# Splitting queries and keys at the end of the first stream's work, one phase ahead of their attention

## The chip, the cores and the metric

The kernel runs on one core of a Trainium2 chip, in one launch. Its time is the device time in microseconds; the median of three runs is 1272.2 us (1271.71 to 1273.64). The engines are PE (TensorE), DVE (VectorE), ACT (ScalarE) and POOL (GpSimd). SP issues all DMAs. Each engine takes its own instructions in order, and they wait for one another through semaphores that count.

## The reference, cut to what matters

Sixteen samples x of 256 tokens by 256 features pass through four blocks. All is float32.

```python
def reference(x, cond, adj, ...):
    x = L0(x, cond, ...)   # w = gelu(ln(cond) @ W1 + b1) @ W2 + b2, cut into a1, bb1, a2, bb2 of rank 8
                           # y = gelu((x @ a1) @ bb1.T);  x + (y @ a2) @ bb2.T
    x = L1(x, cond, adj, ...)
                           # self = [x, q] @ W_self + b; two graph attentions (adj and its transpose)
                           # of 256 tokens on the first 20, 16 heads; x + relu(self + both)
    x = L2(x, cond, ...)   # x + g1 * attention(mod(ln(x)));  x + g2 * mlp(mod(ln(x))), 16 heads, MLP of 1024
    x = L3(x, cond, ...)   # linear attention: softmax(q) over a head, softmax(k) over tokens,
                           # norm, modulation, silu, product with out_W; x + gate * y
    return x
```

The attention of L2 is over 256 by 256 tokens and 16 heads of 16 features:

```python
q, k, v = h @ Wq + bq, h @ Wk + bk, h @ Wv + bv
p = softmax(q @ k.T / sqrt(16));  o = (p @ v) @ Wo + bo
```

## The kernel before, in words

Three samples are in work at a time. F, the first stream, does L0 and L1 of a sample and, at its end, the norm, the modulation and the queries and keys of L2. A does the attention and MLP of L2 on the sample before it, L does L3 on the one before that. A phase is one step of all three: F on sample i+1, A on i, L on i-1. Sixteen samples give fourteen full phases, two with F (and A) at the start and two with A, L and L alone at the end.

The order inside a phase is written out by hand: for each engine a list of stages such as `F:low1 A:v L:n2`, the letter naming the part (N is the sample whose loads are issued next, G is F too, K stands for filler matmuls that run only in phases with one part, and M and T for set-up of modulations and ACT's function tables). `BEGIN` serves the first phases, `ORDER` the full ones, `END` the last two; `phase` and `run` read them. Each stage waits for counted steps of others (`progress`, `at`, `prev`).

The queries and keys are used in float32 accuracy with bfloat16 products. Each is split into three bfloat16 parts whose sum is the number: ACT copies q to the first part (`att_part_q`, c1q), DVE takes the rest (rq), ACT copies that (c2q), DVE subtracts for the third (`att_part_3q`, cq). For k the same: c1k, rk, c2k, ck. SP writes the parts to `scr` in DRAM (`fill_stack`, six DMAs) and gathers them from there into `stack`, one row block for each of six products of parts, in twenty DMAs, of which the first ten serve heads 0 to 7. The attention first forms the scores (`A:m0` to `m7`, two heads each), takes their maxima on DVE, turns these (`x0`, `x1`), and SP puts their negatives as two more rows in `stack` (`negmax`). A second pass of products (`e0` to `e7`) gives scores minus maxima, ACT takes the exponential, PE the product with the values (`p0` to `p3`).

In F, c1q, rq, c2q and c1k are made at the end of the phase; cq, rk, c2k and ck stand at the start of the next one, in A, and with them `A:stack` on SP. `d0` to `d4` are four filler matmuls each. Line 612 is the helper of all products; the names of tiles tell them apart: `SS<-stack` are scores, `FB<-xm_f,W` q and k of L2, `VB<-big_a,W` the second product of the MLP, `LB<-W,xm_l` queries of L3, `FB<-x_,mean_w` the stage `F:sum`, `FB<-x_,W` `F:self`. The tile `big_f` holds q, k and their rests.

Of the kernel before, what the change touches and what calls it, by code (L numbers as in the profile page):

```python
# [20 lines left out]
M = 20  # L21
# [68 lines left out]
        A:v K:b_low2 L:n2 K:b_n2 K:b_low3 K:b_low4 K:b_n2b L:n2b K:b_self K:b_lq L:lq A:d0 A:d1 A:m0 A:m1 A:m2 A:d2  # L90
        A:m3 A:d3 A:m4 A:d4 K:b_gq0 A:x0 A:m5 A:m6 A:m7 L:lk A:x1 K:b_lk K:b_gv K:b_s0 A:e0 A:e1 A:e2 A:e3 A:p0 A:e4
        A:e5 A:p1 K:b_lv A:e6 A:e7 A:p2 A:p3 A:ot L:lv A:yt A:wo L:lkt K:b_lkt A:n1 L:lqt K:b_s1 L:lc A:n1b K:b_lqt
        L:ly A:h0 A:h1 K:b_t0 K:b_lc K:b_t1 K:b_ly K:b_pv L:n3b K:b_n3b K:b_n0 K:b_lo K:b_n0b A:h2 A:h3 A:w2a0 A:w2a1
        L:lo A:w2b0 A:w2b1 K:b_q
    '''.split(),
    "DVE": '''
# [1454 lines left out]
```

## Time and profile before

| | before |
|---|---|
| median of three runs | 1272.2 us |
| profiled execution, its own time | 1273.01 us |
| its span, first to last instruction | 1271.3 us |
| mean granted TensorE clock | 0.991 of full |
| PE, DVE, ACT, POOL busy | 91%, 69%, 43%, 10% |
| DMA moved | 72.51 MB, 57 GB/s on the mean |

A row of the timeline gives start, duration, engine, line, operation, the tiles written and read, and in square brackets how long the engine was idle before it and who ended that. A matmul in float32 has two passes and counts as two (x8 for four). Rows of one kind in direct sequence are merged. The granted clock is a share of 2.4 GHz, whose half is the other level. SPq rows are issues of DMAs, not transfers.

### The profile page before, as it was taken

To read this page: it belongs to the slowest core of one execution; us is meant where nothing else is said; L and a number is where in the kernel's file an instruction comes from. 1 tells how busy PE (TensorE), PEld (TensorE's weight loads), DVE (VectorE), ACT (ScalarE), POOL (GpSimd) and SP (SyncE) were. 2 spreads that over 40 slices of the span, in tenths; PEclk is the share of its full clock that TensorE was granted. 3 is DMA by queue.
4 is the path that set the end of the run, shared out by engine and by line. 5 is a ranking of instruction groups with operands and counts; after the bars stand their busy time and mean duration, and the time that the engine had idled before them with its cause. 6 is when DMAs were issued, how large, how long until landed. Compare 5 with 4: busy or idle time off the path is not lost.

```text
span 1271.3 us, 20256 instructions
## 1 busy us (share of the span) xinstructions
PE 1152.5 (91%) x8070; PEld 881.6 (69%) x8070; DVE 871.9 (69%) x1744; ACT 550.5 (43%) x926; POOL 123.1 (10%) x213
## 2 busy tenths in 40 slices
PE   6887999899999999999999999999999999998788
PEld 2655767677677767767776767767676776777477
DVE  2558485886959586785958587695958678595433
ACT  2034435263553536254453526355453626445332
POOL 1010101010100101010010101010010101001000
PEclk9899999999999999999999999999999999999899
DMA  9512030403012030302103030302203030300200
GB/s 376 223 49 50 24 76 5 88 16 83 24 52 55 12 84 13 84 24 77 31 27 80 1 92 16 84 24 56 51 18 86 5 86 22 77 8 26 59 9 9
DMA packets 49074, 72.51 MB, mean 57 GB/s; under 512 B 8258, under 2 KB 37586, under 8 KB 48082
## 3 DMA queue, kind: packets, MB, share of 16 engines
q1 hardware_dynamic: 48980, 71.21, 20.1%
q8 instruction: 64, 1.05, 0.4%
q14 instruction: 30, 0.25, 0.1%
HBM read 54.12 MB, written 16.79 MB: 56 GB/s over the span
## 4 chain that ended last, share of the span: by engine, by line
PE 48%; DVE 30%; issue 11%; POOL 3%; ACT 3%; SPq 2%; DMA 1%; DVEq 0%; POOLq 0%; ACTq 0%
PE VB L612 13%; PE SS L612 12%; PE FB L612 12%; PE LB L612 6%; DVE mx_ L1368 6%; POOL PR L598 3%; SPq L478 2%; DVE bias L1224 1%; DVE cond_ L1220 1%; DMA stack<-scr 1%; PE FB L780 1%; PE LB L638 1%; DVE x_ L1331 1%; DVE graph L1221 1%; DVE S L1288 1%
## 5 line engine op out<-in xcount | busy, mean ns | idle before, releaser
L1063 ACT ACTIVATE probs<-SS 128x1024 f32<-128x1024 f32 x128 | 124.0, 1026 | 121.9 <-PE SS L612 121.9
L612 PE MATMUL SS<-stack 98*128 98x256 bf16 (+1 forms) x1024 | 149.0, 274 | 29.4 <-ACT probs L1063 16.0
L1368 DVE TENSOR_REDUCE mx_<-SS 128x4 f32<-128x1024 f32 x128 | 149.9, 1211 | 2.8 <-PE SS L612 1.5
L612 PEld LDWEIGHTS SS<-stack 98*128 98x128 bf16 (+1 forms) x1024 | 90.4, 98 | 81.8 <-ACT probs L1063 31.8
L612 PE MATMUL SS<-xm_a,W 128*128 128x256 f32 x512 | 117.3, 382 | 0.1
L612 PE MATMUL VB<-big_a,W 128*128 128x256 f32 x512 | 115.8, 379 | 0.0
L612 PEld LDWEIGHTS SS<-xm_a,W 128*128 128x128 f32 x512 | 94.7, 190 | 17.2 <-issue 5.4
L598 POOL TENSOR_TENSOR PR<-PR,ri_f 128x640 f32<-128x640 f32 x32 | 40.7, 1271 | 668.5 <-DVE ri_f L1299 668.5
L612 PEld LDWEIGHTS VB<-big_a,W 128*128 128x128 f32 x512 | 96.2, 190 | 12.5
L1455 DVE SCALAR_TENSOR_TENSOR sil_l<-sil_l,xm_l 128x512 f32<-128x512 f32 x16 | 11.1, 692 | 87.7 <-ACT sil_l L1104 87.7
L612 PE MATMUL VB<-probs,vp 128*32 128x256 f32 x1024 | 68.5, 385 | 1.9 <-ACT probs L1063 0.2
L612 PE MATMUL FB<-graph,W 128*128 128x256 f32 x256 | 62.0, 385 | 3.4 <-DVE graph L1244 3.0
L612 PE MATMUL LB<-W,xm_l 128*128 128x256 f32 x256 | 63.5, 392 | 1.1 <-ACT xm_l L1026 1.1
L1079 ACT ACTIVATE big_a<-SS,V 128x256 f32<-128x256 f32 x128 | 53.3, 469 | 23.7 <-PE SS L612 23.5
L612 PE MATMUL FB<-xm_f,W 128*128 128x256 f32 x256 | 57.9, 379 | 1.3 <-ACT xm_f L1026 1.3
L612 PEld LDWEIGHTS FB<-graph,W 128*128 128x128 f32 x256 | 46.0, 190 | 12.5 <-DVE graph L1244 7.1
L612 PEld LDWEIGHTS FB<-xm_f,W 128*128 128x128 f32 x256 | 48.6, 190 | 8.0 <-issue 1.5
L612 PEld LDWEIGHTS LB<-W,xm_l 128*128 128x128 f32 x256 | 47.1, 194 | 10.1 <-ACT xm_l L1026 4.5
L1004 ACT ACTIVATE kt<-FB 128x128 f32<-128x128 f32 x16 | 4.4, 277 | 101.6 <-PE FB L612 101.6
L612 PE MATMUL VB<-ident 128*128 128x256 bf16 x320 | 48.3, 274 | 0.0
L612 PEld LDWEIGHTS VB<-probs,vp 128*32 128x32 f32 x1024 | 26.7, 109 | 30.1 <-ACT probs L1063 12.5
L780 PE MATMUL FB<-ident,PR 128*128 128x128 f32 x256 | 34.0, 276 | 14.2 <-POOL PR L598 14.2
(225 smaller groups left out, 2220.6 us busy)
## 6 DMA issues: line engine op xcount, KB each, us to landing
stack<-scr SPq DMA_DIRECT2D x256, 64.0 KB, 3.1
scr<-part SPq DMA_DIRECT2D x96, 128.0 KB, 1.9
stack<-scr SPq DMA_DIRECT2D x64, 128.0 KB, 3.1
graph<-in_adj SPq DMA_DIRECT2D x16, 440.0 KB, 3.3
W<-in_low SPq DMA_DIRECT2D x2, 2048.0 KB, 19.4
x<-in_x SPq DMA_DIRECT2D x16, 256.0 KB, 2.8
W<-in_w SPq DMA_DIRECT2D x1, 4096.0 KB, 16.7
out_x<-lout SPq DMA_DIRECT2D x16, 256.0 KB, 2.0
```

What stands on the lines that cost most here:

```text
L478: sp.dma_start(stack[j * DH:(j + n) * DH, k, i * HALF:(i + 1) * HALF, :].rearrange("p h t -> p (h t)"), src).then_inc(stacked[i], 16)
L598: pool.tensor_tensor(PR[:, t, :, 0:M], PR[:, t, :, 0:M], ri_f[:, t, :].unsqueeze(2).to_broadcast([P, 2 * H, M]), ALU.mult)\
L612: return pe.matmul(out_, lhsT, rhs, start=start, stop=stop)
L638: last = pe.transpose(bank[:, c * T + t * P:c * T + (t + 1) * P], src[:, t, c * P:(c + 1) * P], ident[:, :])
L780: last = pe.transpose(FB[:, g // 4, g % 4 * P:(g % 4 + 1) * P], PR[:, t, 4 * g:4 * g + 4, :].rearrange("p h m -> p (h m)"), ident[:, :])
L1063: act.activation(probs[:, u % 4, :, :].rearrange("p a t -> p (a t)"), SS[:, u % 2, :], ACT.Exp)\
L1079: last = act.activation(hid[:, m, :], AB[(i + 2) % 4][:, k * T:(k + 1) * T], ACT.Gelu, bias=vec("mb1")[:, m:m + 1])
L1220: dve.tensor_reduce(flat[0], edges, AX, ALU.add).then_inc(*dve_adj.inc("cond"))
L1221: dve.tensor_tensor(weighted, edges, row("wl").unsqueeze(1).to_broadcast([P, TT * 2 * M, NL]), ALU.mult)\
L1224: dve.tensor_reduce(flat[2], weighted, AX, ALU.add).then_inc(*dve_adj.inc("vb"))
L1288: dve.tensor_tensor(scores, scores, heads(bias), ALU.add).then_inc(*dve_gat.inc(f"a{t}"))
L1368: dve.tensor_reduce(mx2[:, :, 2 * u:2 * u + 2].rearrange("p t k -> p k t"), SS[:, u % 2, :].rearrange("p (k t n) -> p k t n", k=2, t=TT), ...
```

## The change

`cq`, `rk`, `c2k`, `ck` and the whole of `fill_stack` become stages of F, written with the letter S, which runs on the same sample as F at the end of the phase. Their steps are counted in progress counters of their own, `act_split` and `dve_split`. Since they now run while the attention of the sample before may be unfinished, three kinds of waits are added: the writes to `scr` wait for the last sample's gathers, the first copy of q waits for the last sample's writes, and the modulation that makes `nf.xm` waits for PE's product with the values of the sample before.

All stage lists are also new. In `ORDER` the first scores stand before `F:sum`, `L:n2b` and `F:self`; `L:lq` follows `x0`; `F:gq1` and `F:gkt` follow `e1`; `L:lo` is the last stage of a phase. POOL takes `L:xb3` and `A:xb2` between the two multiplications `G:r0` and `G:r1`. In `BEGIN` the adjacency work (`G:adj`) moves ahead of `F:sum` on DVE, the modulations `M:mod` on PE move ahead of the second scores, and the fillers K stand elsewhere. In `END` scores stand ahead of most of L.

```diff
 ORDER = {
     "DVE": '''
-        A:cq A:rk F:low1 A:v A:ck L:n2 F:low3 L:n2b F:low4 F:sum L:lq F:self A:m0 A:m1 F:gq0 A:m2 A:m3 A:m4 A:x0 A:m5
...
+        F:low1 A:v L:n2 F:low3 L:n2b F:low4 A:m0 A:m1 A:m2 F:sum A:m3 F:self A:m4 A:x0 L:lq A:m5 A:m6 A:m7 F:gq0 A:x1
...
+        F:q F:rq F:k S:cq S:rk S:ck L:tanh A:w2b L:lo
...
     "SP": '''
-        A:stack A:neg0 N:x A:neg1 N:adj L:store
+        N:x A:neg0 A:neg1 S:stack L:store N:adj
...
-        act_att = progress("act_att", "c2k e0 e1 e2 e3 e4 o0 e5 e6 e7 o1 y")
-        dve_att = progress("dve_att", "cq rk vp ck m0 m1 m2 m3 m4 hi0 lo0 m5 m6 m7 hi1 lo1 ri yq x3")
+        act_split = progress("act_split", "c2k")
+        dve_split = progress("dve_split", "cq rk ck")
+        act_att = progress("act_att", "e0 e1 e2 e3 e4 o0 e5 e6 e7 o1 y")
+        dve_att = progress("dve_att", "vp m0 m1 m2 m3 m4 hi0 lo0 m5 m6 m7 hi1 lo1 ri yq x3")
...
-            parts = {"A": a, "L": lin, "F": first, "G": first, "N": following, "M": alone, "T": a or lin or first,
+            parts = {"A": a, "L": lin, "F": first, "G": first, "S": first, "N": following, "M": alone, "T": a or lin or first,
...
             def fill_stack(it, s):
+                if not begun(it, s):
+                    for i in range(2):
+                        sp.wait_ge(*count(stacked[i], it, s, 16 * N_STACK, 1))
...
             def modulate_0(it, s):
                 act.wait_ge(*pool_f.at(s, it, "par"))
+                act.wait_ge(*pe_att.prev(s, it, "v"))
...
             def att_part_q(it, s):
                 act.wait_ge(*dve_qk.at(s, it, "q"))
+                if not begun(it, s):
+                    act.wait_ge(*count(first_out, it, s, 64, 1))
+                    act.wait_ge(*count(third_out, it, s, 32, 1))
```

PE, the start of a full phase, before (`up` starts F's low-rank block, `VB<-W,xm_f` is the product with the values, `SS<-stack` are scores of A, `VB<-ident` fillers):

```order
L717 MATMUL FB<-ident,up 128x128 x2
L612 MATMUL FB<-x,down 32x256 x4
L612 MATMUL VB<-W,xm_f 128x256 x4
L612 MATMUL FB<-y_,upT 128x256 x2
L631 MATMUL LB<-ident,x_ 128x128 x4
L612 MATMUL VB<-ident 128x256 x4
L612 MATMUL FB<-zq,down 32x256 x4
L612 MATMUL FB<-y_,upT 128x256 x2
L638 MATMUL LB<-ident,xn_l 128x128 x4
L612 MATMUL VB<-ident 128x256 x4
L612 MATMUL FB<-x_,mean_w 128x256 x2
L612 MATMUL LB<-W,xm_l 128x256 x4
```

and now:

```order
L636 MATMUL LB<-ident,x_ 128x128 x4
L617 MATMUL FB<-zq,down 32x256 x4
L617 MATMUL VB<-ident 128x256 x4
L617 MATMUL FB<-y_,upT 128x256 x2
L617 MATMUL VB<-ident 128x256 x4
L617 MATMUL SS<-stack 128x256 x8
L617 MATMUL FB<-x_,mean_w 128x256 x2
L643 MATMUL LB<-ident,xn_l 128x128 x4
L617 MATMUL SS<-stack 128x256 x4
L617 MATMUL VB<-ident 128x256 x4
L617 MATMUL SS<-stack 128x256 x4
L617 MATMUL FB<-x_,W 128x256 x4
```

The first two scores now stand directly behind F's second expansion and its filler; before, they stood behind `mean_w`, L's q and `self`.

DVE, from the end of one phase into the next, before (`big_f` and `part` are the split, `sil_l` the SiLU product of L, `x_<-VB` is x4 and `lout` the output):

```order
L1455 SCALAR_TENSOR_TENSOR sil_l<-sil_l,xm_l 128x512
L1331 SCALAR_TENSOR_TENSOR lout<-LB,par_l,lout 128x256 x2
L1340 TENSOR_SCALAR big_f<-FB,V 128x256 x2
L1346 TENSOR_TENSOR big_f<-big_f,part 128x512
L1340 TENSOR_SCALAR big_f<-FB,V 128x256 x2
L1331 SCALAR_TENSOR_TENSOR x_<-VB,par_a,xb 128x256 x2
L1350 TENSOR_TENSOR part<-big_f,part 128x512
L1354 TENSOR_TENSOR big_f<-big_f,part 128x512
L1201 COPY upT<-FB 128x256
L1204 COPY y_<-FB 128x256
L1362 TENSOR_TENSOR vp<-VB,R 128x32x16
L1358 TENSOR_TENSOR part<-big_f,part 128x512
```

and now:

```order
L1349 TENSOR_SCALAR big_f<-FB,V 128x256 x2
L1355 TENSOR_TENSOR big_f<-big_f,part 128x512
L1349 TENSOR_SCALAR big_f<-FB,V 128x256 x2
L1359 TENSOR_TENSOR part<-big_f,part 128x512
L1363 TENSOR_TENSOR big_f<-big_f,part 128x512
L1367 TENSOR_TENSOR part<-big_f,part 128x512
L1464 SCALAR_TENSOR_TENSOR sil_l<-sil_l,xm_l 128x512
L1340 SCALAR_TENSOR_TENSOR x_<-VB,par_a,xb 128x256 x2
L1340 SCALAR_TENSOR_TENSOR lout<-LB,par_l,lout 128x256 x2
L1210 COPY upT<-FB 128x256
```

The six operations of the split now stand together, ahead of the SiLU product, x4 and the output.

POOL, the middle of a full phase, before (`PR` are the two multiplications `G:r0` and `G:r1`, `lout<-x_` is `L:xb3`, the second `xb<-x_` is `A:xb2`):

```order
L570 COPY par_a<-par_all 128x12
L579 TENSOR_TENSOR xb<-x_,par_a 128x512
L598 TENSOR_TENSOR PR<-PR,ri_f 128x32x20 x2
L565 COPY par_f<-par_all 128x4
L579 TENSOR_TENSOR lout<-x_,par_l 128x512
L579 TENSOR_TENSOR xb<-x_,par_a 128x512
```

and now:

```order
L584 TENSOR_TENSOR xb<-x_,par_a 128x512
L603 TENSOR_TENSOR PR<-PR,ri_f 128x32x20
L584 TENSOR_TENSOR lout<-x_,par_l 128x512
L584 TENSOR_TENSOR xb<-x_,par_a 128x512
L603 TENSOR_TENSOR PR<-PR,ri_f 128x32x20
L570 COPY par_f<-par_all 128x4
```

The two additions stand between the multiplications, so the second of these follows them.

## Rows read from the trace of the kernel before

**Rows 1.** The page: engines (busy us, share, instructions) and the chain by engine.

```profile
PE 1152.5 (91%) x8070; PEld 881.6 (69%) x8070; DVE 871.9 (69%) x1744; ACT 550.5 (43%) x926; POOL 123.1 (10%) x213
...
PE 48%; DVE 30%; issue 11%; POOL 3%; ACT 3%; SPq 2%; DMA 1%; DVEq 0%; POOLq 0%; ACTq 0%
```

**Rows 2.** Stretches: their us, then busy us of each engine, clock, DMA share.

```profile
core 0: us, PE busy (x) PEld busy (x) DVE busy (x) ACT busy (x) POOL busy (x), PEclk, DMA share, GB/s
152.70:1170.20 1017.50, 950.60 (x6707) 735.29 (x6705) 749.52 (x1498) 473.56 (x798) 102.73 (x164) 1.00 0.19 46
...
602.00:637.00 35.00, 31.98 (x277) 23.95 (x277) 33.53 (x59) 15.21 (x24) 2.95 (x4) 1.00 0.15 38
30.00:84.00 54.00, 45.60 (x320) 33.20 (x320) 28.99 (x66) 10.24 (x16) 4.53 (x10) 0.87 0.35 142
...
1170.20:1237.30 67.10, 52.18 (x321) 39.07 (x321) 30.39 (x59) 24.87 (x43) 4.23 (x5) 0.92 0.16 40
```

**Rows 3.** Timeline of PE in one full phase (start us, us, engine, line, operation).

```profile
589.20 0.38 PE L717 MATMUL FB<-ident,up 128*128 128x128 f32 x2
...
602.12 1.05 PE L612 MATMUL SS<-stack 96*128 96x256 bf16 x8
...
636.64 1.09 PE L780 MATMUL FB<-ident,PR 128*128 128x128 f32 x8 [0.91 <-POOL PR L598]
```

**Rows 4.** Timeline of DVE in the same phase.

```profile
596.50 0.68 DVE L1212 TENSOR_TENSOR x_<-FB,x 128x512 f32<-128x512 f32 x1
598.70 0.88 DVE L1236 TENSOR_SCALAR zq<-FB,par_f 128x256 f32<-128x256 f32 x2 [1.53 <-PE FB L612]
600.43 0.69 DVE L1403 TENSOR_TENSOR q<-LB,R 128x512 f32<-128x512 f32 x1 [0.85 <-PE LB L612]
...
602.49 0.87 DVE L1244 SCALAR_TENSOR_TENSOR graph<-FB,V,zq 128x256 f32<-128x256 f32 x2
603.28 2.34 DVE L1368 TENSOR_REDUCE mx_<-SS 128x4 f32<-128x1024 f32 x2
...
628.66 0.36 DVE L1383 RECIPROCAL ri_a<-SS 128x32 f32<-128x32 f32 x1 [0.40 <-PE SS L874]
...
634.89 0.35 DVE L1299 RECIPROCAL ri_f<-sm_f 128x32 f32<-128x32 f32 x1
```

**Rows 5.** Timelines of PE, DVE and ACT round the split.

```profile
651.11 3.62 PE L612 MATMUL FB<-xm_f,W 128*128 128x256 f32 x16
...
657.63 0.87 DVE L1340 TENSOR_SCALAR big_f<-FB,V 128x256 f32<-128x256 f32 x2
...
665.61 0.68 DVE L1358 TENSOR_TENSOR part<-big_f,part 128x512 bf16<-128x512 f32 x1
...
664.15 0.63 ACT L1055 ACTIVATE part<-big_f 128x512 bf16<-128x512 f32 x1 [2.81 <-DVE big_f L1354]
```

**Rows 6.** Timelines of SP's issues, and of PE at the scores behind them.

```profile
661.36 5.84 SPq L475 DMA_DIRECT2D scr<-part  x6
667.30 10.66 SPq L478 DMA_DIRECT2D stack<-scr  x20
...
675.13 1.05 PE L612 MATMUL SS<-stack 96*128 96x256 bf16 x8 [0.47 <-DMA stack<-scr]
```

**Rows 7.** Timelines of DVE and POOL in the second phase, where two operations meet.

```profile
121.09 1.32 DVE L1288 TENSOR_TENSOR S<-S,bias 128x640 f32<-128x640 f32 x1
...
120.46 1.27 POOL L598 TENSOR_TENSOR PR<-PR,ri_f 128x640 f32<-128x640 f32 x1 [45.33 <-DVE ri_f L1299]
```

**Rows 8.** Timeline of PE in the last phase with A.

```profile
1179.88 3.78 PE L612 MATMUL LB<-W,xm_l 128*128 128x256 f32 x8 [1.11 <-ACT xm_l L1026]
...
1184.65 1.04 PE L612 MATMUL SS<-stack 96*128 96x256 bf16 x8
...
1196.87 0.64 PE L837 MATMUL VB<-ident,mx_ 128*8 128x128 f32 x2
```

**Rows 9.** Timeline of DVE in the first sample's phase.

```profile
60.58 0.82 DVE L1285 TENSOR_TENSOR S<-FB,mask 128x640 f32<-128x640 f32 x1 [0.84 <-PE FB L612]
```

More of the change, by code:

```diff
@@ L89 @@
     "PE": '''
[L90 to L94, printed above, removed]
+        K:b_low2 K:b_n2 L:n2 K:b_low3 K:b_low4 A:v A:d0 K:b_n2b K:b_self A:d1 A:m0 A:m1 K:b_lq A:m2 A:d2 A:m3 A:d3
+        A:m4 A:d4 A:x0 A:m5 L:n2b A:m6 K:b_gq0 A:m7 K:b_lk L:lq A:x1 A:e0 A:e1 A:e2 L:lk K:b_gv K:b_s0 A:e3 A:p0 A:e4
+        A:e5 A:p1 K:b_lv A:e6 A:e7 K:b_lkt A:p2 A:p3 A:ot L:lv A:yt A:wo K:b_s1 L:lkt K:b_lqt A:n1 L:lqt K:b_t0 L:lc
+        K:b_lc A:n1b L:ly A:h0 K:b_t1 K:b_ly K:b_pv K:b_n3b A:h1 A:h2 A:h3 A:w2a0 L:n3b A:w2a1 A:w2b0 K:b_n0 A:w2b1
+        K:b_lo K:b_n0b L:lo K:b_q
     '''.split(),
     "DVE": '''
-        A:cq A:rk A:v A:ck L:n2 L:n2b L:lq A:m0 A:m1 A:m2 A:m3 A:m4 A:x0 A:m5 A:m6 A:m7 A:x1 L:lk A:ot L:lv L:ls A:wo
-        A:n1 A:n1b L:lc L:ly L:n3b L:tanh L:lo A:w2b
+        L:n2 L:n2b A:v A:m0 A:m1 A:m2 A:m3 A:m4 A:x0 A:m5 A:m6 A:m7 A:x1 L:lq L:lk A:ot L:lv L:ls A:wo A:n1 A:n1b L:lc
+        L:ly L:n3b L:tanh A:w2b L:lo
     '''.split(),
     "ACT": '''
-        A:rk T:exp L:n2 L:n2b L:lq A:e0 A:e1 A:e2 A:e3 A:e4 A:p1 A:e5 A:e6 A:e7 L:lk A:p3 A:yt L:lkt L:lqt A:n1 A:n1b
-        L:ly T:gelu A:h0 A:h1 A:h2 A:h3 L:n3b L:tanh
+        T:exp L:n2 L:n2b A:e0 A:e1 A:e2 A:e3 L:lq A:e4 A:p1 A:e5 A:e6 A:e7 L:lk A:p3 A:yt L:lkt L:lqt A:n1 A:n1b
+        T:gelu A:h0 A:h1 T:exp L:ly T:gelu A:h2 A:h3 L:n3b L:tanh
     '''.split(),
     "POOL": '''
-        L:parl L:xb3 A:para A:xb1 A:xb2
+        L:parl A:para A:xb1 A:xb2 L:xb3
     '''.split(),
     "SP": '''
-        A:stack A:neg0 A:neg1 L:store
+        A:neg0 A:neg1 L:store
     '''.split(),
@@ L964, in _ @@
         def _(act):
-            for p in (act_low, act_gat, *act_ln, act_qk, act_att, act_mlp, act_lin):
+            for p in (act_low, act_gat, *act_ln, act_qk, act_split, act_att, act_mlp, act_lin):
                 p.begin(act)
@@ L1053, in att_part_2k @@
             def att_part_2k(it, s):
-                act.wait_ge(*dve_att.at(s, it, "rk"))
-                act.activation(part[:, 1, 1], rest[:, 1], ACT.Copy).then_inc(*act_att.inc("c2k"))
+                act.wait_ge(*dve_split.at(s, it, "rk"))
+                act.activation(part[:, 1, 1], rest[:, 1], ACT.Copy).then_inc(*act_split.inc("c2k"))
             def att_exp(it, s, u):
@@ L1123, in _ @@
         def _(dve):
-            for p in (dve_low, dve_adj, dve_gat, *dve_ln, dve_qk, dve_att, dve_mlp, dve_lin):
+            for p in (dve_low, dve_adj, dve_gat, *dve_ln, dve_qk, dve_split, dve_att, dve_mlp, dve_lin):
                 p.begin(dve)
```

55 lines of the change are left out of this document (27 added, 28 removed).

## The prediction

> **What bounds the kernel now.** I read the page's table of engines first [rows 1]: PE is busy 91% of the span, DVE 69%. The chain of waits beside it says that PE's share is not the whole answer: 48% of the chain lies on PE, 30% on DVE. Next come the stretches [rows 2]. From 152.7 to 1170.2 us fourteen equal phases run (three samples at once: A attention, L third block, F first stream), so one takes 1017.5/14 = 72.68 us, of which PE is busy 950.6/14 = 67.9 us. That leaves 4.8 us a phase to be had from waits. Inside a phase the stretch 602 to 637 tells where they come from: DVE is busy 33.53 of 35 us there. So a phase has two parts. From the first maximum of the scores (call its start M) to the second reciprocal of the graph softmax (R) DVE works without a pause and PE waits for it; before M and after R PE leads and DVE waits.
>
> Times below count from the start of the phase, 589.20 (the transposes of `up`) [rows 3]. M is at 603.28, +14.1, and R ends at 634.89 + 0.35 = 635.24, +46.0 [rows 4]. POOL then multiplies (1.27 us [rows 7]), and PE's second transposes of PR start at 636.64 after a wait of 0.91 for it, +47.4 [rows 3]. From there to the end of the phase PE has hardly a gap.
>
> **The split, moved.** No work is added: four operations (third part of q, rest, second and third part of k) and 26 DMAs per sample stand at the end of a phase instead of at the start of the next. Before, DVE starts the split at 657.63 behind the output of the third block and ends it at 666.29, 8.7 us later, past the start of the next phase at about 661.8 [rows 5]. Now it follows PE's q at once. PE's q and k began at 651.11 right after a quarter of the MLP's second product, and still do (that product needs the first gelus only). Half of them takes 1.7 us, so DVE gets q at about 652.6. The chain q, copy, rest, copy, third part, and the same for k alternates between DVE (0.61 to 0.87 us each) and ACT (0.63), with one modulation of L between on ACT: first parts of k at 656.3, second at 657.8, third at 658.5. Behind it on DVE wait the SiLU product of L, then x4 (needed by PE's v of the next phase) and `lout`. PE's three quarters of the MLP (24 passes, 5.2 us by the 3.62 for 16 in rows 5) now run before `lo` and hide this: the SiLU product ends at 659.3, `lo` is due at 659.9. The end of the phase keeps its length. Margin 0.6 us.
>
> The first writes go out at 656.4, which is -5.3 of the next phase, where they stood at 661.36. From first write to landed first half (PE waited 0.47 us for it until 675.13) it was 13.8 us; from first gather, 7.8 [rows 6]. The gathers wait for the landing of the second parts' writes, about 2.5 us behind the copy (664.15 + 0.63 to 667.30 [rows 5, 6]): 660.3, so landed at 668.1, +6.5. SP has nothing else then; the adjacency load and the output store stand behind the gathers now and are wanted 17 us later or more. Three waits are added: of the gathers' writes for the last gathers, of the first part of q for the last writes, of the modulation for the last PE product with v. Behind them stand SP's writes and ACT's split. The first two end with transfers that landed some 50 us before, the third with a product from near the phase's start; they cost nothing.
>
> **M moves.** The order puts the first two score products directly behind the second expansion and before `mean_w`, `L:lq`, `self`. PE reached them at 602.12, +12.9 [rows 3]; without these three (4.6 us) and with some 1.5 us of waits gone it is about +6.8, just behind the landing. DVE's last work before is the add that makes x1, which ended at 596.50 + 0.68, +8.0 [rows 4]. One third-part subtraction less stands ahead of it: I take 0.2 us, so M is at +7.75.
>
> **DVE's stretch.** Before, 635.24 - 603.28 = 31.96, with 0.4 us of waiting for the attention transposes. What stood ahead of M now stands in it: `zq` (0.80 us to its next), the three operations of L's q (600.43 to 602.49, 2.06) and `graph` (0.79) [rows 4]. So 31.96 - 0.4 + 3.65 = 35.2 us, and R ends at +42.95 instead of +46.04: 3.1 us gained. The wait that had been theirs (1.5 and 0.85 us before `zq` and L's q) is what goes.
>
> **POOL.** Now `xb3` stands between the two multiplications and `xb2` too. `xb3` would start at +38.1, when POOL is done with the first, and DVE wants its `S<-S,bias` at +38.7. The trace has such a meeting: at 121.09 this operation took 1.32 us instead of 0.82, while POOL's multiplication ran to 121.73 [rows 7]. I charge 0.45 us a phase, on the stretch. Without meeting it is 0, at the worst the whole of `xb3`, 1.04. `xb2` fits beside reductions: it ends at about R, costs 0 to 0.3, taken 0. This speaks against the change, by 14 x 0.45 = 6 us.
> The Trainium skill (SBUF — State Buffer, Who interferes with whom) says of this that DVE and GpSimd share a port pair as an exclusive lock, that a DVE instruction with two SBUF inputs contends with a GpSimd instruction that reads SBUF, and that the loser blocks fully. By it the delay would run up to the end of `xb3`; the trace nearly agrees (121.09 to 121.73 would be 0.64 blocked, 0.50 was seen).
>
> **After R.** `L:lc` now stands before `A:n1` on DVE: 0.58 us later for the norm, of which PE's late transposes hide about half. Cost 0.25; 0 to 0.58.
>
> Per phase: 3.1 - 0.45 - 0.25 = 2.4 us, new period 70.3, above PE's 67.9. Fourteen: 33.6 us. Bounds: nothing if the gathers are late (below), 4.8 if PE never waits.
>
> **The edges.** In the phase with A and L alone (1170.2 to 1237.3) there is nothing to hide the gathers: scores begin at 1184.65, +14.4, and the second transposed maxima at 1196.87, +26.7, with PE at a clock of 0.92 on the mean [rows 2, 8]. New: scores at +6.6 (landing), four maxima, the second half landed at +12, three more: the same transposes at about +18.5. Then L's q and k products, which stood ahead of it, fall into waits for exponentials. I take 8.2 us; bounds 3 and 10. The order there still leaves PE waiting for DVE and the gathers. L's q took 3.78 us for 8 passes, at the lower of the two levels (1.2 GHz), where a full phase has 3.62 for 16 [rows 5, 8]. If the granted clock falls for as long again, nothing more is lost than before; if it stays at 2.4 GHz, 2 us more are won.
> The Trainium skill (TensorE: Matmul & The Clock Gate, What's actually happening) has it that activity releases the throttle and idling brings it back. The rows agree: PE is busy in only 52 of 67 us there, and a wait of 1.11 us stands right before the slow product. By this rule the phase would pay again; the sum stays, since its price is in the rows before.
> The first sample's phase (30 to 84, 54 us) had its second score tile at DVE only at 60.58, after a wait of 0.84 for PE [rows 9], which ran fillers and modulations, and the adjacency work ahead of its first. These move: 1.5 us. The second (84 to 152.7) waits for gathers as before, then DVE's stretch is rid of the adjacency work, and I take 1.5 us of that as arriving at the end (a guess by the like gain in the first). The last phase changes in fillers only: -0.5 to +0.5. Together 2.7 us, from 0 to 6.
>
> **Sum.** 33.6 + 8.2 + 2.7 = 44.5. The profiled execution took 1273.0 us (span 1271.3, 1.7 around it), so 1228.5; the median of the runs, 1272.2, lies 0.8 below it. Forecast 1228 us, own range 1217 to 1240.
>
> **Rivals.**
> *The gathers decide (slower).* PE is in order and the first score product now stands ahead of `mean_w`, L's normalised turn and `self`. If the first half lands at +6.8 + d, the whole stretch is late by d. It breaks even at 14 d = 44.5, d = 3.2, a landing at +10. For it speaks that the split took 8.7 us before against 5.9 in my reckoning, that the gathers took 10.7 us for twenty, and that reads of `scr` follow so close behind the writes. Against it: the 8.7 us contain 3 us of foreign work on DVE and one wait, and the DMA share of the period is 0.19 [rows 2]. With d = 3.7, 1228 + 52 = 1280.
> *Half is lost.* If the split keeps its 8.7 us, third parts come at 661.3, the SiLU product at 662.0 and `lo` 2.1 us late: 2.4 becomes 0.3 a phase, 1228 + 29 = 1257. A mean between this and the forecast, or small waits of PE of 0.1 to 0.3 before each score product, gives 1240 to 1257.
> *No meeting on POOL and a wide edge.* 6 us less, and 4 from the edges: 1218 or lower.
> *It does nothing.* Another wait takes all: for it, DVE and PE both lead by turns; against it, the wait for `zq` and L's q has an owner that goes.
>
> **How the numbers follow.** Less than 0.2% (2.5 us) can't be told from no change. Forecast (1217 to 1240) 0.60; half lost (1240 to 1269) 0.17; better than 1217 0.10; no change 0.05; slower 0.08. Faster is 0.87, same 0.05, slower 0.08. The range to hold eight in ten runs from 1213 to 1254: it leaves out the far ends of both.
>
> **What would show it.** Period from the 32 transposes of `up`: 70.3 us. First maximum on DVE 7.7 us behind them, no DMA named before it. DVE busy from M to R with under 1 us of gaps. `S<-S,bias` with a second length near 1.3 us. `lo` without a wait. Scores of the last sample 8 us sooner. It is wrong if DMA stands before the score products with more than 0.5 us a phase, if `sil_l` or x4 is what PE waits for at the phase's end, or if the second transposes of PR don't move forward by 2 us or more.

## The result and the profile after

| | before | after |
|---|---|---|
| median of the runs (us) | 1272.25 (1271.71 to 1273.64, 4 runs) | 1211.78 (1210.2 to 1212.35, 4 runs) |
| profiled execution, span | 1273.0, 1271.3 | 1211.38, 1209.7 |
| ratio after/before | | 0.9521, 95% interval 0.9505 to 0.9538 |
| one full phase, mean | 72.68 | 69.18 |

The change takes 60.5 us off, where 44.5 were forecast; 1211.78 lies 1.2 us under the low end of the range (1213). The direction was right, the size too small.

The page of the changed kernel, engines and chain, as in [rows 1]:

```profile
PE 1123.6 (93%) x8070; PEld 879.1 (73%) x8070; DVE 876.3 (72%) x1744; ACT 551.1 (46%) x930; POOL 111.9 (9%) x213
...
PE 63%; DVE 26%; issue 3%; DMA 3%; POOL 2%; ACT 2%; SPq 1%; DVEq 0%; ACTq 0%; POOLq 0%
```

DVE does 4 us more in all, PE 29 us less for the same 8070 products. 20.2 us of the 29 lie in the full phases, where the granted clock was 1.00 both times. One 256-column float32 product is recorded at 0.38 us, but sixteen in a row at 3.62, so an unbroken row counts as less busy time; how much of the 29 us that explains was not worked out. `issue` fell from 11% of the chain to 3%.

Stretches of the changed kernel, to be laid beside [rows 2]: the fourteen full phases, the stretch from the first maximum to the second reciprocal in one of them, the first sample's phase, the last phase with A.

```profile
148.80:1117.40 968.60, 930.42 (x6707) 736.84 (x6705) 754.75 (x1498) 470.53 (x799) 92.17 (x163) 1.00 0.20 49
571.78:607.14 35.36, 34.40 (x291) 27.07 (x289) 34.50 (x57) 15.63 (x24) 3.31 (x3) 1.00 0.13 39
31.90:82.48 50.58, 43.66 (x324) 32.28 (x325) 29.79 (x66) 10.86 (x16) 4.48 (x10) 0.93 0.33 138
1117.35:1176.96 59.61, 48.54 (x334) 37.63 (x333) 28.42 (x58) 25.63 (x43) 3.50 (x6) 1.00 0.17 31
```

968.6/14 = 69.19 us a phase. The last phase with A took 59.6 us for 68.4 before (to the start of the last phase, 1238.57), and PE's clock stayed at its upper level there (1.00 for 0.92).

One full phase, PE, as in [rows 3]:

```profile
564.24 0.38 PE L722 MATMUL FB<-ident,up 128*128 128x128 f32 x2
...
570.92 1.04 PE L617 MATMUL SS<-stack 96*128 96x256 bf16 x8
...
608.54 1.09 PE L785 MATMUL FB<-ident,PR 128*128 128x128 f32 x8 [1.43 <-POOL PR L603]
...
612.82 3.50 PE L617 MATMUL SS<-xm_a,W 128*128 128x256 f32 x15
...
633.37 0.38 PE L722 MATMUL FB<-ident,up 128*128 128x128 f32 x2
```

The scores start at +6.68 with no DMA named before them (+12.92 before), the second PR transposes at +44.3 (+47.4), the MLP at +48.58 (+51.72), the next phase at +69.13. DVE in the same phase, as in [rows 4]:

```profile
571.18 0.68 DVE L1221 TENSOR_TENSOR x_<-FB,x 128x512 f32<-128x512 f32 x1
571.78 3.48 DVE L1377 TENSOR_REDUCE mx_<-SS 128x4 f32<-128x1024 f32 x3
...
602.25 1.16 DVE L1297 TENSOR_TENSOR S<-S,bias 128x640 f32<-128x640 f32 x1
...
605.04 0.87 DVE L1340 SCALAR_TENSOR_TENSOR x_<-SS,par_a,xb 128x256 f32<-128x256 f32 x2
...
606.79 0.35 DVE L1308 RECIPROCAL ri_f<-sm_f 128x32 f32<-128x32 f32 x1
```

M is at +7.54 and R ends at +42.90. The meeting with POOL is there: 1.16 us where this operation otherwise takes 0.82. The split and SP's issues at the phase's end (DVE, then SP), beside [rows 5, 6]:

```profile
624.50 0.88 DVE L1349 TENSOR_SCALAR big_f<-FB,V 128x256 f32<-128x256 f32 x2 [4.21 <-PE FB L617]
...
629.63 0.69 DVE L1367 TENSOR_TENSOR part<-big_f,part 128x512 bf16<-128x512 f32 x1 [0.69 <-ACT part L1064]
```
```profile
628.29 3.27 SPq L480 DMA_DIRECT2D scr<-part  x6
632.07 9.12 SPq L483 DMA_DIRECT2D stack<-scr  x20
```

The split takes 5.8 us for 8.7, the writes go out at -5.1 of the next phase (633.37), the gathers at -1.3.

**The ledger of the gain.** Full phases 14 x 3.50 = 49.0 us. Last phase with A 8.8. The two first stretches 3.4 and 2.4. Less 1.9 us by which the first sample's phase began later (31.9 for 30.0; with the same lists there it began at 30.1 to 32.0 in the experiments, so this is the profile's, not the change's). Together 61.7, the spans differ by 61.6.

### The profile page after: what moved, and what is told of

It reads as the page before. It is cut to its first block, busy times and chain, and to the rows that moved or that the text cites. A ratio compares the mean times of both kernels' runs of the same rounds, so it can differ in the third digit from the quotient of the medians.

```text
span 1209.7 us, 20292 instructions
## 1 busy us (share of the span) xinstructions
PE 1123.6 (93%) x8070; PEld 879.1 (73%) x8070; DVE 876.3 (72%) x1744; ACT 551.1 (46%) x930; POOL 111.9 (9%) x213
## 4 chain that ended last, share of the span: by engine, by line
PE 63%; DVE 26%; issue 3%; DMA 3%; POOL 2%; ACT 2%; SPq 1%; DVEq 0%; ACTq 0%; POOLq 0%
PE FB L617 19%; PE SS L617 17%; PE VB L617 13%; PE LB L617 8%; DVE S L1297 2%; DVE S L1294 2%; DVE mx_f L1299 2%; DVE sm_f L1306 2%; DVE S L1301 2%; DMA W<-in_low 2%; POOL PR L603 2%; PE FB L785 1%; DVE bias L1233 1%; DVE cond_ L1229 1%; DVE graph L1230 1%
## 5 line engine op out<-in xcount | busy, mean ns | idle before, releaser
L617 PE MATMUL SS<-stack 98*128 98x256 bf16 (+1 forms) x1024 | 144.6, 273 | 9.1 <-ACT probs L1072 3.7
L617 PEld LDWEIGHTS SS<-stack 98*128 98x128 bf16 (+1 forms) x1024 | 93.7, 97 | 45.8 <-issue 12.5
L1349 DVE TENSOR_SCALAR big_f<-FB,V 128x256 f32<-128x256 f32 x64 | 27.9, 478 | 67.5 <-PE FB L617 67.5
L617 PE MATMUL LB<-W,xm_l 128*128 128x256 f32 x256 | 60.6, 379 | 0.0
L1005 ACT ACTIVATE zq<-FB 128x512 f32<-128x512 f32 x16 | 9.6, 598 | 109.1 <-PE FB L617 109.1
```

Source lines behind the costliest of these rows:

```text
L617: return pe.matmul(out_, lhsT, rhs, start=start, stop=stop)
L1349: last = dve.tensor_scalar(qk[:, k, c, :], FB[:, k, c * T:(c + 1) * T], vec(b)[:, c:c + 1], 1.0 / DH if k == 0 else 1.0, ALU.add, ALU.mult)
```

## The experiments

Twelve kernels ran, each beside the kernel before on the same chip. Columns of the table below: ratio to the kernel before with its 95% interval; then from each profile the usual length of a full phase (the mean of thirteen in brackets where they vary), and the place of M and the end of R in it.

| kernel | median us | ratio | full phase | M | R |
|---|---|---|---|---|---|
| before | 1272.25 | 1 | 72.53 (72.68) | +14.07 | +46.03 |
| after | 1211.78 | 0.9521 (0.9505 to 0.9538) | 69.13 (69.18) | +7.54 | +42.90 |
| e1: move, old lists | 1268.74 | 0.9965 (0.9947 to 0.9983) | 72.55 | +14.07 | +46.03 |
| e2: new lists, no move | 1356.75 | 1.0666 (1.0648 to 1.0684) | (78.6) | (+15.4) | (+52.4) |
| e11: first part old | 1252.02 | 0.9841 (0.9826 to 0.9855) | 72.03 | +13.72 | +45.81 |
| e8: adjacency ahead | 1208.89 | 0.948 (0.944 to 0.952) | 69.00 | +7.54 | +42.77 |
| e3: xb3 last on POOL | 1208.83 | 0.9492 (0.9478 to 0.9507) | 69.00 | +7.54 | +42.77 |
| e9: e8 and e3 together | 1208.85 | 0.9485 (0.9451 to 0.9519) | 69.00 | | |
| e10: ly before t1 | 1208.77 | 0.9505 (0.9488 to 0.9522) | 69.04 | +7.54 | +42.89 |
| e7: n1 before lc | 1210.06 | 0.9512 (0.9497 to 0.9527) | 69.13 (69.20) | +7.54 | +42.89 |
| e4a: 3 more writes | 1221.70 | 0.9601 (0.9577 to 0.9626) | (69.57) | (+7.98) | |
| e4b: 8 more writes | 1286.36 | 1.0101 (1.0083 to 1.0119) | (73.88) | (+10.74) | |
| e5: old list at the beginning | 1220.67 | 0.9577 (0.9543 to 0.9612) | 69.13 | | |
| e6: old list at the end | 1216.16 | 0.9543 (0.951 to 0.9576) | 69.13 | | |

e1, e3, e4a and e4b ran in one set, e5, e6, e8 and the combination e9 in a second, e2, e7, e10 and e11 in a third. A caution for the small differences: the first sample's phase ends at 84.0 us before and at 80.7 to 83.1 us in the profiles of the kernels with the new list at the beginning, so some 2 us between any two of these come from the start and not from the edit. Two things move there: the phase begins at 30.1 to 32.0, and its length goes with the granted clock over it (with the new list 50.6 us at 0.93, 51.2 to 51.4 at 0.90 in e3, e8 and e11, 52.6 at 0.87 in e2). The sets ran on different chips, where the kernel before had medians of 1273.9, 1274.4 and 1272.7; a difference of medians between sets is good to 2 us or so. The usual phase repeats to 0.02 us and carries the conclusions.

**The move alone (e1).** The order lists are those of before for every engine and part of the program, with only the split's stages in their new place:

```diff
 ORDER = {                       (DVE; the stages S: are the moved split)
-        A:cq A:rk F:low1 A:v A:ck L:n2 F:low3 L:n2b F:low4 F:sum L:lq F:self A:m0 A:m1 ...
+        F:low1 A:v L:n2 F:low3 L:n2b F:low4 F:sum L:lq F:self A:m0 A:m1 ...
...
+        F:pv F:n0 F:n0b L:tanh L:lo F:q F:rq F:k S:cq S:rk A:w2b S:ck
```

> The split and its gathers stand one phase ahead, as in the changed kernel, but every other stage keeps its place in the lists of before. Theory A (the phase became shorter because the first scores and maxima could be put some 6.6 us earlier in the lists, and the move alone only takes away the waits for the stack): before the move the trace had 11.0 us of weight loads and 4.8 us of products waiting for DMA at the scores, and a few waits of DVE behind the split, so 1272 falls by 6 to 16, to about 1262. Rival B (the work itself left the stretch from the start of a phase to its first maximum, whatever the order): nearly all of the 60 us, about 1212 to 1220.

Measured: 0.9965, some 4.5 us less. That is just short of the 6 to 16 us of theory A, and rival B is out. The profiled spans differ by 5.6 us, and none of it lies in the usual full phase: 2.7 are in the first sample's phase, 1.6 in irregular phases of before, 1.6 at the end. So the waits of the weight loads for the stack, on which theory A counted, cost the full phase nothing. The full phase is that of before to 0.02 us, M and R stand where they stood. In its place PE runs `mean_w`, L's q and `self` right up to the scores, which now wait for nothing and are still at +12.75:

```profile
585.58 0.38 PE L722 MATMUL FB<-ident,up 128*128 128x128 f32 x2
...
593.94 1.03 PE L617 MATMUL FB<-x_,mean_w 128*128 128x256 f32 x4
594.80 1.97 PE L617 MATMUL LB<-W,xm_l 128*128 128x256 f32 x8
596.61 1.89 PE L617 MATMUL FB<-x_,W 128*128 128x256 f32 x8
598.33 0.93 PE L617 MATMUL SS<-stack 96*128 96x256 bf16 x7
```

Three operations of DVE and one of ACT left the start of the phase and nothing that counts moved up: PE's own order kept the scores there.

**The lists alone (e2).** The kernel before, with the new lists; the split stays at the start of the phase that uses it.

```diff
 (DVE)
-        A:cq A:rk F:low1 A:v A:ck L:n2 F:low3 L:n2b F:low4 F:sum L:lq F:self A:m0 A:m1 ...
+        A:cq A:rk F:low1 A:v A:ck L:n2 F:low3 L:n2b F:low4 A:m0 A:m1 A:m2 F:sum A:m3 F:self A:m4 A:x0 L:lq ...
```

> The kernel before with the new lists of stages, but the split and its gathers at the start of the phase in which they are used. Theory A (the lists shorten a phase only if the stack is there at +6.7 us; with the split in the phase the gathers land near +12.7 us, so that PE stands before the scores for some 6 us, and the first maximum stays at +14.1 while the stretch behind it keeps the 35.4 us that it has in the new lists): a phase of 14.1 + 35.4 + 5.7 + 20.6 = 75.8 us, 14 x 6.6 = 92 us over the changed kernel, about 1300, slower than before; at least 1272 if PE catches up in part. Rival B (the lists give the gain by themselves): 1212 to 1230.

Measured: 1.0666, worse than theory A said; rival B is out. The PE timeline of a phase, and the stretches from its start to the scores, to 660 us, to its end:

```profile
622.51 0.38 PE L716 MATMUL FB<-ident,up 128*128 128x128 f32 x2
637.17 1.89 PE L611 MATMUL SS<-stack 96*128 96x256 bf16 x8 [7.56 <-DMA stack<-scr]
```
```profile
622.50:637.10 14.60, 6.60 (x47) 3.54 (x45) 6.91 (x17) 3.01 (x5) 2.23 (x3) 0.90 0.66 175
637.10:660.00 22.90, 22.83 (x175) 18.50 (x176) 20.23 (x31) 6.83 (x13) 0.00 (x0) 0.92 0.19 36
660.00:700.90 40.90, 38.55 (x259) 31.51 (x257) 26.74 (x60) 23.65 (x40) 5.26 (x9) 1.00 0.00 1
```

PE stands 7.56 us before the scores. They come at +14.7 and M at +15.7 in this phase, 1.6 us later than expected: SP had the output store and the adjacency load ahead of the split's writes, so the first write went out at +2.1 (-0.4 in the kernel before) and the first gather at +7.25 (+5.6). Behind the wait the granted clock is at 0.92 on the mean, and 8 score products take 1.89 us for 1.04 (1.2 instead of 2.4 GHz): M to R takes 36.7 us for 35.4. So 75.8 + 1.6 + 1.4 = 78.8; 78.7 was measured in this phase. The two experiments together: the move is worth nothing in a full phase without the lists, the lists cost 6 us a phase without the move.

**Which half of the lists (e11).** The changed kernel, with the old order on PE, DVE and ACT in the first part of the steady phases:

```diff
 ORDER = {                       (PE)
-        F:low1 A:v F:low2 L:n2 F:low3 A:d0 F:low4 A:d1 A:m0 A:m1 F:sum L:n2b A:m2 A:d2 A:m3 F:self A:d3 ...
+        F:low1 A:v F:low2 L:n2 A:d0 F:low3 F:low4 L:n2b A:d1 F:sum L:lq F:self A:m0 A:m1 F:gq0 A:m2 ...
```

> The changed kernel, in whose steady phases PE's, DVE's and ACT's lists have the order of before up to the first softmax scores s0 (DVE up to the adjacency work, ACT up to lk), and the new order behind it. Theory A (the steady gain comes from the place of the first maximum): it stays at +14.1, the reciprocal's end at +46.0, the rest of the phase keeps the 5.7 and 20.55 us of the changed kernel, so a phase takes 72.3 us: 14 x 3.1 = +44, about 1256. Rival B (the gain comes from the second half: lc ahead of n1, tanh and lo behind the split): a phase of 69.1 to 69.5 us, 1212 to 1217.

Measured: a phase of 72.03 for the 72.3 of theory A; M +13.72, R +45.81. Of the 3.4 us between e1 and the changed kernel the first part of the lists gives 2.9 and the rest, with POOL's and SP's lists in it, 0.5 (72.55 to 72.03). The 2.9 are two terms: M comes 6.18 us earlier (+13.72 to +7.54), and the stretch from M to R grows by 3.3 (32.1 to 35.4), since the work that stood ahead of M now stands in it.

**Is it DVE's stretch? (e8).** The adjacency work and its load stand one phase ahead, where DVE waits 4.2 us for q:

```diff
 (DVE)
-        F:gv L:lk F:gq1 F:gk G:adj F:s0 L:lv L:ls F:r0 ... F:pv F:n0 F:n0b F:q ...
+        F:gv L:lk F:gq1 F:gk F:s0 L:lv L:ls F:r0 ... F:pv F:n0 F:n0b N:adj F:q ...
 (SP)
-        N:x A:neg0 A:neg1 S:stack L:store N:adj
+        N:adj N:x A:neg0 A:neg1 S:stack L:store
```

> The changed kernel with the adjacency work on DVE (six instructions, some 3.9 us a phase) and its load one phase ahead too, behind n0b, where DVE waits 4.2 us for the products of q. Theory A (the phase is still bound by the stretch from the first maximum to the last softmax sum, 35.4 us of DVE without a gap): that stretch loses 3.9 us and PE becomes the bound; PE waits some 2.3 us a phase, of which 1.4 hang on DVE's and POOL's chain, so the gain is 14 x 1.4 = 20 us, about 1192. Rival B (PE bounds the phase already; its 1.4 us behind POOL stay where they are, since the transposes follow the scores on PE and not DVE's chain): no change, 1212 +-3.

Measured: 1208.89 and a phase of 69.00 us, 0.13 less. This refutes the reason that I had gone by since the prediction. DVE lost 3.7 us of its 34.5 between M and R, and R moved by 0.13 us. The stretch M to R of this kernel, and DVE in it:

```profile
571.43:606.67 35.24, 34.31 (x291) 27.05 (x289) 30.79 (x51) 15.59 (x24) 3.30 (x3) 1.00 0.12 37
```
```profile
591.82 0.82 DVE L1302 TENSOR_TENSOR S<-FB,mask 128x640 f32<-128x640 f32 x1 [1.73 <-PE FB L617]
...
599.96 0.36 DVE L1400 RECIPROCAL ri_a<-SS 128x32 f32<-128x32 f32 x1 [1.11 <-PE SS L879]
...
604.68 0.88 DVE L1348 SCALAR_TENSOR_TENSOR x_<-SS,par_a,xb 128x256 f32<-128x256 f32 x2 [0.24 <-PE SS L617]
605.48 0.81 DVE L1314 TENSOR_REDUCE sm_f<-PR 128x32 f32<-128x640 f32 x1
```

What DVE no longer does it now waits, 3.4 of 3.8 us for PE. The add of `x_` is the one that ends it: from the phase's start (563.90) it stands at +40.78, and in the changed kernel at +40.80 (605.04 above), although there nothing is named before it. In the changed kernel PE is busy 34.40 of the 35.36 us, and DVE 34.50: two engines that are both full, and the page alone doesn't say which of them holds the other. Rival B is what happened, in the changed kernel: what holds `x_` there is PE's order, with one wait of 0.69 us for ACT's copy of `big_a` in it. No run takes work from DVE in the kernel before.

**The meeting with POOL (e3, e9).** POOL's `xb3` behind `parf`:

```diff
 (POOL)
-        F:low F:parq L:parl A:para A:xb1 G:r0 L:xb3 A:xb2 G:r1 F:parf
+        F:low F:parq L:parl A:para A:xb1 G:r0 A:xb2 G:r1 F:parf L:xb3
```

> The changed kernel, with POOL's product xb3 moved behind parf, so that it no longer runs beside the second reciprocal and what PE's transposes wait for. Theory A (DVE's and POOL's meeting costs the chain 0.34 us a phase: the stretched 1.16 us reciprocals against 0.82): 14 phases of 0.34 give -4.8 us, about 1207. Rival B (the end of that stretch is set by POOL's own product r1, which waits for the reciprocal and hides it, or the meeting only moves elsewhere): no change, 1212 +-1.

Measured: the stretched operation is back at 0.82 (the median of the 32 is 825 ns for 990), and a phase falls by 0.13 us, not by 0.34:

```profile
600.36 0.82 DVE L1297 TENSOR_TENSOR S<-S,bias 128x640 f32<-128x640 f32 x1
...
603.13 0.88 DVE L1340 SCALAR_TENSOR_TENSOR x_<-SS,par_a,xb 128x256 f32<-128x256 f32 x2 [0.24 <-PE SS L617]
```

`x_` now waits 0.24 us for PE. So most of the 0.34 us is absorbed by a wait that stands right behind. It is the same floor as in e8: DVE's chain was the longer one by 0.13 us, no more. The mechanism of theory A exists, its price on the phase is a third of what the operation shows. Both edits together:

> The kernel with the adjacency work one phase ahead, and POOL's product xb3 behind parf as well. Theory A (two shares of the same DVE chain): the time of the kernel with the adjacency work ahead, less 0 to 3 us, since PE is the bound by then: about 1190. Rival B (each gives its own share, -3 us again): 3 us below that kernel's.

Measured 1208.85 (0.9485, 0.9451 to 0.9519) and the same 69.00 us a phase: theory A on the shares, since each had already reached PE's floor. The 1190 that both expectations hung on did not come.

**The wait for POOL (e10).** `t1` are the second transposes of PR, `ly` is L's product with its context (`LB<-lctx,q3s`), `pv` the graph's product with its values (`FB<-big_f,vbd`). PE's longest wait left in a phase, 1.43 us ahead of t1, was to be filled with ly:

```diff
 (PE)
-        ... A:wo F:t0 L:lc A:n1 F:t1 L:ly A:n1b F:pv A:h0 ...
+        ... A:wo F:t0 L:lc A:n1 L:ly F:t1 A:n1b F:pv A:h0 ...
```

> The changed kernel, with PE's products ly (1.06 us) ahead of the second transposes t1, where PE waits 1.43 us a phase for POOL. Theory A (that wait is on a chain: t1 is followed by ACT's copy of 1.02 us and then pv, which would start at the same time as now): no change, 1212 +-2, and the wait shows up behind t1 instead. Rival B (each idle us of PE is a us of the phase): ly starts at 0.5 us behind the reciprocal's end and takes 0.85 us of the wait, 14 x 0.85 = -12, about 1200.

The same part of PE's timeline, in this kernel (phase start 561.64):

```profile
605.03 1.16 PE L617 MATMUL LB<-lctx,q3s 128*128 128x128 f32 x8 [0.51 <-DVE lctx L1447]
606.02 1.04 PE L785 MATMUL FB<-ident,PR 128*128 128x128 f32 x8
607.63 0.66 PE L643 MATMUL SS<-ident,xn_a 128*128 128x128 f32 x4 [0.57 <-DVE xn_a L1335]
608.22 2.00 PE L617 MATMUL FB<-big_f,vbd 128*64 128x256 f32 x16
610.15 3.72 PE L617 MATMUL SS<-xm_a,W 128*128 128x256 f32 x16
```

The wait of 1.43 for POOL became 0.51 for `lctx` and 0.57 for `xn_a`. t1 stands at +44.38 (+44.30), the MLP at +48.51 (+48.58), a phase is 0.09 us shorter. Theory A. The two chains that meet before the MLP (POOL's product, t1, copy, pv; and output projection, norm, modulation) seem to be both nearly as long as the time that PE has between; this is read from the two new waits, no run shortens either chain.

**lc ahead of n1 (e7).** `n1` are the moments for the norm ahead of the MLP (`stats_a`), `lc` scales L's context (`lctx`).

```diff
 (DVE)
-        ... F:r1 L:lc A:n1 A:n1b ...
+        ... F:r1 A:n1 L:lc A:n1b ...
```

> The changed kernel, with DVE's first moments n1 ahead of lc in the steady phases, as before the change. Theory A (the term of 0.25 us a phase that was taken for lc standing ahead of n1): 14 x 0.25 = -3.5, about 1208. Rival B (PE reaches the transposes n1b 0 to 0.1 us after they could start, so lc ahead of n1 costs nothing; ahead of it n1 can only delay ly): 1212 to 1216.

Measured: a phase of 69.13, as in the changed kernel. The median, 1210.06, is within the spread of the starts. Rival B: the term of 0.25 us was none.

**How late may the gathers be (e4a, e4b).** 3 or 8 more writes of 64 KB on SP ahead of the gathers (a wait for those of the last sample goes with them):

```diff
+                for k in range(3):
+                    sp.dma_start(spare_d[k], mean_w[:, :]).then_inc(spare_out, 16)
```

> The changed kernel with 3 more writes of 64 KB to DRAM on SP between the writes of the parts and the gathers, in every phase: the gathers begin some 1.3 us later (0.42 to 0.45 us of SP for each). Theory A (the scores start within about 0.2 us of the last gather's landing, so that the change has used up nearly all of that margin): 14 x (1.3 - 0.2) = +15 us, about 1227. Rival B (the gathers have a margin of over 1.3 us before the scores): no change, 1212.

> As the kernel with 3 more writes, with 8: the gathers begin some 3.4 us later. Theory A (margin of about 0.2 us): 14 x (3.4 - 0.2) = +45 us, about 1257, with products or weight loads of the scores waiting for DMA some 3 us a phase. Rival B (a margin of 1.5 to 3 us, or other work of PE that fills the wait): +5 to +20 us, 1217 to 1232. Rival C (the margin is over 3.4 us): 1212.

Three writes put the gathers 1.1 us later (4.89 us behind the first write for 3.78), eight 3.5 us (7.25). With three, M moves from +7.59 to +7.98 on the mean of thirteen phases, and a phase by 0.39 us. So the margin was some 0.7 us on the mean, and not the same in each phase (the wait was 1.6 us in one, and none in another). The 9.9 us are 2.5 in the second stretch, 13 x 0.39 = 5.1 in full phases, the rest behind them. With eight, M moves by 3.15 us (a margin of 0.3) and the phase by 4.7. The other 1.6 lie behind M and go with the clock: PE after such a wait, and the stretches of this phase (start 672.52) from there on:

```profile
682.11 1.89 PE L626 MATMUL SS<-stack 96*128 96x256 bf16 x8 [2.75 <-DMA stack<-scr]
683.79 1.92 PE L626 MATMUL FB<-x_,mean_w 128*128 128x256 f32 x4
```
```profile
672.52:683.00 10.48, 7.41 (x52) 4.18 (x51) 5.20 (x14) 2.38 (x4) 1.36 (x3) 0.92 0.70 157
683.00:700.00 17.00, 17.00 (x121) 13.79 (x120) 14.40 (x20) 1.30 (x3) 0.00 (x0) 0.85 0.31 78
700.00:722.00 22.00, 20.09 (x176) 15.23 (x173) 21.25 (x41) 14.33 (x21) 4.19 (x4) 1.00 0.01 2
```

The same two groups take 1.04 and 1.13 us in the changed kernel. Theory A of e4a was too dear (15 us for 9.9), that of e4b too cheap (45 for 74.6), and the price for each us of delay is not constant.

**The edges (e5, e6).** The changed kernel with the old lists for the first two samples, or for the last phases.

```diff
 BEGIN = {                       (e5, PE; END likewise in e6)
-        F:low1 K:b_low2 A:v F:low2 F:low3 A:d0 F:low4 F:sum A:d1 F:self A:m0 A:m1 F:gq0 A:m2 ...
+        K:b_low2 F:low1 A:v F:low2 F:low3 A:d0 F:low4 A:d1 K:b_n2 F:sum F:self K:b_low3 F:gq0 A:m0 A:m1 A:m2 ...
```

> The changed kernel, with the lists of before for the first two samples (the split still stands one phase ahead in them). Theory A (the new lists of the beginning gave some 4 of the 5.8 us that the two first stretches lost, the move of the work the rest): 1212 + 4 = 1216. Rival B (the beginning is shorter by the move alone): 1212 +-1. Rival C (the 1.9 us by which the first sample started later in the changed kernel came from its lists too, so that keeping the old ones gives it back): 1212 + 4 - 1.9 = 1214.

> The changed kernel, with the lists of before for the last phases, after the steady loop. Theory A (the last attention phase fell from 68.4 to 59.6 us because the new list puts the first scores ahead and nothing but them stands in front of DVE's maxima): 1212 + 8 = 1220. Rival B (it fell because the split left it): no change, 1212 +-2.

e5 loses 8.9 us by the medians (7.1 by the ratios), about twice what theory A had. The second stretch is 68.7 us long, as before and as in e1, for 66.3 with the new list: 2.4 us that belong to the list. The first full phase behind it takes 73.8 us for 69.5: 4.3 that no theory had. In it PE waited 2.72 us for the gathers, M is 2.7 us later, and from M to R the granted clock was 0.95 and the stretch 1.7 us longer: much the same price as in e4b. The rest lies in the first sample's phase, 54.0 us for 50.6. With the same old list it took 54.0 us in e5 and before, where the granted clock over it was 0.87, and 51.3 in e1, where it was 0.97; with the new list at 0.87 it took 52.6 (e2). So by one pair of profiles the new list gives 1.4 us there at the same clock, and the other 2 us go with the clock.

e6 loses 4.4 us by the medians (2.8 by the ratios), half of theory A's 8 or less. Its profile has 5.9 us more from the start of the last full phase to the end. With e1, where the end is 1.6 us shorter than before, the list has the greater part of the 8.8 and the move a smaller one; the exact shares are not settled.

## Why the prediction was too small

**What bounds the kernel.** The count was right (PE idles 4.8 us a phase on the mean), but it was no floor: PE's busy time fell as well. The reason was wrong: I read 33.53 busy us of 35 on DVE as "PE waits for it". PE was busy 31.98 of the same 35 [rows 2]. Of its 4.6 idle us in that phase only 2.0 lay between M and R, and there its waits name ACT (1.1 us) ahead of DVE (0.6). From the phase's start to M and from M to R, before, and from the start to M in the changed kernel (its M to R stands above):

```profile
589.20:603.28 14.08, 12.40 (x79) 8.39 (x77) 10.63 (x25) 4.66 (x8) 1.96 (x2) 1.00 0.52 145
603.28:635.24 31.96, 29.97 (x263) 22.60 (x264) 30.64 (x50) 14.08 (x21) 1.27 (x1) 1.00 0.14 35
```
```profile
564.24:571.78 7.54, 7.22 (x55) 4.31 (x53) 5.12 (x15) 2.38 (x4) 1.36 (x3) 1.00 0.68 158
```

PE's idle time fell from 1.7 to 0.3 us ahead of M and from 2.0 to 1.0 between M and R, and rose from 0.9 to 1.4 behind R. In the changed kernel both engines are busy 97% of the stretch, and e3 and e8 show that DVE's chain is the longer one by 0.13 us only. The 35.2 us that I added up from DVE's operations came out at 35.36, and at 35.23 without the meeting on POOL: the sum was good, but PE's order is as long to 0.13 us, so a us more or less on DVE is not a us of the phase. Whether DVE held PE in the kernel before was not tested. PE's waits in a phase, before and after:

```profile
PE FB L780 <- POOL PR L598: 0.9, 1, 0.9
PE SS L612 <- ACT probs L1063: 0.9, 2, 0.6
PE LB L638 <- DVE xn_l L1326: 0.7, 1, 0.7
PE FB L612 <- DVE y_ L1208: 0.5, 1, 0.5
```
```profile
PE FB L785 <- POOL PR L603: 1.4, 1, 1.4
PE SS L617 <- ACT big_a L1082: 0.7, 1, 0.7
PE FB L617 <- DVE y_ L1217: 0.2, 1, 0.2
```

(Columns: us in total, times, longest.) Before there are five more of 0.2 to 0.3; PE idles 72.54 - 67.96 = 4.6 us in that phase, after 69.13 - 66.45 = 2.7. So 1.9 of the 3.4 us are idle time that went, and 1.5 are busy time that went with it.

**The split, moved.** Right. DVE's q came at 624.5, -8.9 of the next phase, near the forecast (-9.2); the SiLU product ended at 630.93 and `lo` waited for nothing. The writes were expected at -5.3 and went at -5.1. The end of the phase was to keep its length; it lost 0.27 us a phase (20.55 for 20.82).

**M and R.** M was forecast at +7.75 and came at +7.54. R was forecast at +42.95 before the charge for POOL, and came at +42.90 with it: 3.13 us gained. Without the meeting it is at +42.77 (e3), earlier than forecast because M is.

**The step that failed: the two charges.** The prediction took 0.45 us a phase for the meeting on POOL and 0.25 for lc ahead of n1: 2.4 instead of 3.1. The meeting lengthened its operation by 0.34 us but the phase by 0.13 only (e3), since DVE had to wait for PE's output projection right behind it; and lc ahead of n1 cost nothing (e7; from R to the MLP it was 5.7 us before and after). Behind the first charge stood the step that PE waits for DVE all through the stretch, by which every us of DVE is a us of R. The term of 2.4 us measured 3.50. In us over fourteen phases: the charges 14 x (0.70 - 0.13) = 8.0, M and rounding 2.2 (M was 0.21 us earlier than forecast), the end of the phase 3.8, and 1.4 for the irregular phases of before (one took 73.84 us, one 73.12) that the changed kernel hardly has. The 3.8 are a term that the prediction put at nothing.
The rule of the Trainium skill (SBUF — State Buffer, Who interferes with whom) that the loser blocks fully describes the operation roughly: `xb3` ran from 601.69 to 602.73 and the add began at 602.25, so 0.48 by the rule and 0.34 seen. It says nothing of what the block costs behind it.

**The edges.** The last phase with A gave 8.8 us (8.2 forecast). Its scores came at +6.1 and the second transposed maxima at +17.1, both a little sooner than forecast (+6.6, +18.5). But the clock stayed at 2.4 GHz too, which the prediction left possible and did not count: L's q took 1.89 us for 3.78, L's next product 1.89 for 3.18. By the prediction's own estimate of 2 us for that, some 6.8 are left for the order against 8.2 forecast, so the closeness is partly luck. PE's longest wait ahead of the low clock, before, and L's q in the changed kernel:

```profile
1177.66 1.11 PE L638 MATMUL LB<-ident,xn_l 128*128 128x128 f32 x4 [3.94 <-DVE xn_l L1326]
```
```profile
1132.60 1.89 PE L617 MATMUL LB<-W,xm_l 128*128 128x256 f32 x8
```

The prediction named only the wait of 1.11 us as standing before the slow product; the one of 3.94 stands 2 us ahead of it. The new order has no wait over 1.67 us in that part. The beginning gave 5.8 for 2.7, less 1.9 us of a later start; some 2 of the 5.8 go with the clock (e5). Together 1.8 us more than said. 8.0 + 2.2 + 3.8 + 1.4 + 1.8 = 17.2, and the difference between 61.6 and 44.5 is 17.1.

**The rivals.** That the gathers decide was the right danger: in the changed kernel they cost 0.05 us a phase (M at 7.59 on the mean), with 0.3 to 0.7 us of margin behind that. Its price was too low for large delays: 3.15 us late cost 4.7 a phase (e4b, with the clock), and that kernel is slower than before although the whole gain of 60 us stood against it. "No meeting on POOL and a wide edge", which I gave 0.10, is nearest in the number; the meeting was there, and cost little.

**No better version.** e3, e8 and e10 each have a ratio 0.002 to 0.004 below the changed kernel's, with intervals that touch or overlap; by the phases they gain 1 to 2 us, the rest is the start. e3 is the cheapest of them.

## What to carry to other kernels

When two engines are both nearly full in a stretch (here PE 91% and DVE 96% before, 97% each after), the busy share doesn't tell which one holds the other: take work from one of them, and see whether the end moves. A move of work in time is worth only what the order behind it makes of it; here the move and the new order gave 0.3% and -6.7% alone and 4.8% together, so they have to be priced as one. And an operation that is stretched by a neighbour costs its stretch only if nothing else was to be waited for just behind it.

## What was not expected of the hardware

A wait of PE can cost more than its length: after 2.75 us the granted clock was 0.85 over the next 17 us, so that 3.15 us of delay became 4.7 a phase. After 7.56 us it was 0.92 over the next 23; there it had fallen to 0.90 on the mean already in the 14.6 us with the wait. Waits of 0.7 and 1.43 us in each phase of the changed kernel left it at 1.00. The end of the first sample's phase moves by some 2 us from one profile to the next (80.7 to 83.1 us with the same lists), which is as much as several of the edits here are worth. Its length follows the granted clock over it (50.6 us at 0.93, 51.2 to 51.4 at 0.90); why that clock differs from one execution to the next, and whether the arrival of weights has a part in it, was not tested.
